# A graph network's neighbour sums: gathers in chunks of 128 edges, 36 wide matmuls per tile, relative node numbers in SBUF

### Which function is being tuned?

```python
h = max(layernorm(x), 0)
agg = segment_sum(h[src], dst)                      # neighbour sums
h1 = relu(agg @ W_rel + b_rel + h @ W_root)
i, f, g, o = split(h1 @ W_ih.T + b_ih + b_hh)
x = x + (sigmoid(o) * tanh(sigmoid(i) * tanh(g))) @ W_fc + b_fc
h = max(layernorm(x), 0)
s, m, cnt = segment_sum(edge, dst), segment_max(edge, dst), counts(dst)
h = concat([h, s, m or 0, s / max(cnt, 1), u])
x = x + relu(h @ W1 + b1) @ W2 + b2 + h_nodes       # h_nodes: the normalized nodes
```

### What does the change do?

The chunk of 128 consecutive edges replaces the unit of 1024. Source and destination tables are loaded once in chunks, transposed on TensorE and kept in SBUF; the loop loads no indices. GpSimd's gathers are unrolled: groups of 4 chunks go into a ring of 48 chunk slots. Each tile takes 36 chunks from a start read out of a table, in four pieces of nine one-hots and nine matmuls of 512 columns (both float16 halves at once); the slot of a chunk is worked out in a register. All 36 add up in one PSUM bank; VectorE adds the two halves and the table of sums is gone. The relative node numbers lie in SBUF as float16, one instruction per tile. In the prologue the coarse search goes to ScalarE, the low halves from GpSimd to VectorE, the seven groups' scales are worked out in two batches, and all groups of x have buffers of their own. ScalarE writes its second edge block transposed into a buffer of its own, from which VectorE sums it. A tile whose edges don't fit goes to a slower second pass, as before.

```diff
@@ constants
-UPI = 4
-RING = 4
+CPT = 32
+GR = 4
+RC = 48
+ST = 9
+KP = 4
+MARGIN = 4
+LANDED = (3, 5, 7, 9)
@@ GpSimd, main loop
-                for q in range(UPI):
-                    if q == 2 and T:
-                        gather_blocks(1, i - 1)
...
-                        pool.wait_ge(pair_done, ended(pool, u2 + 1) + (u2 + 1 + DONE0))
...
-                    for j in range(J):
-                        pool.indirect_dma_start(rows[q % 2][:, j, :], None, hsplit,
-                                                bass.IndirectOffsetOnAxis(ap=sidx[:, q, j:j + 1], axis=0)
-                                                ).then_inc(rows_in[q % 2], 16)
+            def granule(u):
+                if u > 0 and pieces_before(u) > pieces_before(u - 1):
+                    pool.wait_ge(piece_done, pieces_before(u))
+                if u >= GPT:
+                    pool.wait_ge(rows_in[u % GPT], u // GPT * (16 * GR))
+                for j in range(gathered(u)):
+                    pool.indirect_dma_start(rows[:, (u * GR + j) % RC, :], None, hsplit,
+                                            bass.IndirectOffsetOnAxis(ap=sidxT[:, u * GR + j:u * GR + j + 1], axis=0)
+                                            ).then_inc(rows_in[u % GPT], 16)
+            for i in range(NT):
+                for q in range(GPT):
+                    if q == GPT // 2 and i >= 1:
+                        gather_blocks(1, i - 1)
+                    granule(i * GPT + q)
+                gather_blocks(0, i)
+            gather_blocks(1, NT - 1)
@@ TensorE
-                    for j in range(J):
-                        for half in range(2):
-                            last = mm(acc[:, ds(bank, 1), 0:D], hot[:, ds(k, 1), :, j],
-                                      rows[q][:, j, half * D:(half + 1) * D], j + half == 0, j + half == J)
+            def piece(t, k, c):
+                pe.wait_ge(hot_ready, KP * t + k + 1)
+                if k == 0 and not first(t):
+                    pe.wait_ge(agg_ready, t)
...
+                for j in range(ST):
+                    slot = pe.snap((c + (ST * k + j)) % RC)
+                    last = mm(acc[:, :], hot[:, k, :, j], rows[:, ds(slot, 1), :].rearrange("p o d -> p (o d)"),
+                              k + j == 0, k == KP - 1 and j == ST - 1)
+                last.then_inc(piece_done, 1)
@@ VectorE
-                    ts(pdrel[:, ds(k, 1), :], dtab[:, ds(u * J, J)], tile_of(base, t), None, ALU.subtract
...
-                    tt(hot[:, ds(k, 1), :, :].rearrange("p o n j -> p (o n) j"), col8[:, :, :],
-                       pdrel[:, ds(k, 1), :].to_broadcast([P, P, J]), ALU.is_equal).then_inc(hot_ready, 1)
-                    add_sums(p)
+            def relative(t):
+                c = first_chunk(dve, t)
+                ts(drel_f, dtab[:, ds(c, KP * ST)], tile_of(base, t), None, ALU.subtract
+                   ).then_inc(drel_ready, 1)
+                dve.wait_ge(drel_ready, t + 1)
+            def one_hot(t, k):
+                if not first(t):
+                    dve.wait_ge(piece_done, KP * (t - 1) + k + 1)
+                tt(hot[:, k, :, :], colS[:, :, :], drels[:, k, :].unsqueeze(1).to_broadcast([P, P, ST]), ALU.is_equal
+                   ).then_inc(hot_ready, 1)
+            def sum_halves(n):
+                dve.wait_ge(piece_done, KP * n + KP)
+                if not first(n):
+                    dve.wait_ge(te_T, n)
+                copy(aggs[:, :], acc[:, D:2 * D]).then_inc(low_copied, 1)
+                dve.wait_ge(low_copied, n + 1)
+                tt(aggs[:, :], acc[:, 0:D], aggs[:, :], ALU.add).then_inc(agg_ready, 1)
@@ VectorE, prologue (raw_tables, tables, norms, low_half, place are new or regrouped)
+            HALF = 4
+            for g in range(NG):
+                stats(g)
+                coarse_out(g)
+                if g == 1:
+                    raw_tables()
+                if g == HALF - 1:
+                    norms(0, HALF)
+                if g >= 2:
+                    place(g - 2)
+                if g == 3:
+                    tables()
+                if g >= NG - 2:
+                    low_half(g - (NG - 2))
+            norms(HALF, NG)
...
```

More of the change, by code:

```diff
@@ L43 @@
 FAR = 10000000.0
-PAIRS = NU + NT
-assert NU == UPI * NT and NT % LNG == 0 and E % SB == 0
+assert NU == 4 * NT and NT % LNG == 0 and E % SB == 0 and RC % GR == 0
 def build(nc, x, src, dst, edge, wrel, brel, wroot, wih, bih, bhh, wfc, bfc, u0, w1, b1, w2, b2, out):
@@ L98, in build @@
         bnow = sb("bnow", [P, NR], u32)
-        tab = sb("tab", [1, NU + 2], i32)
+        ctab = sb("ctab", [1, 3 * 64], i32)
         flags = sb("flags", [1, 2], i32)
[L102 to L105, removed]
+        rows = sb("rows", [P, RC, 2 * D], f16)
+        hotb = sb("hot", [P, KP * P * ST], f16)
+        hot = hotb[:, :].rearrange("p (k n j) -> p k n j", k=KP, n=P)
+        drel = sb("drel", [P, KP * ST], f16)
+        colS = sb("colS", [P, P, ST], f16)
         xblk = [sb(f"xblk{r}", [P, K, F], f32) for r in range(NR)]
         xneg = sb("xneg", [P, K, F], f32)
+        xown = sb("xown", [P, K, F], f32)
         mask = sb("mask", [P, NR, K], f32)
@@ L142, in build @@
         wihf = Wih[:, :, :, :].rearrange("p k g m -> p (k g m)")
[L143 to L146, removed]
+        rowsf = rows[:, :, :].rearrange("p j n -> p (j n)").bitcast(f32)
+        hotf = hotb[:, :].bitcast(f32)
@@ L147, in build @@
+        xg = [group(rowsf, g * GX, f32) for g in range(NG - 1)] + [group(hotf, 0, f32)]
+        hg = [group(wihf, q * GX, f32) for q in range(3)]
+        hs = [group(W1h[:, :, :].rearrange("p k m -> p (k m)"), 0, f16),
+              group(W2[:, :, :].rearrange("p k m -> p (k m)"), 0, f16)]
         rs_s, nm_s = rcnt, hasany
-        SLOTS = 7
+        SLOTS = 14
         x0f = xblk[0][:, :, :].rearrange("p k f -> p (k f)")
-        fine = [x0f[:, q * SB:(q + 1) * SB].bitcast(i32) for q in range(SLOTS)]
@@ L151, in build @@
-        x1f = xblk[1][:, :, :].rearrange("p k f -> p (k f)")
-        ends_b = x1f[:, 0:NB // 2].bitcast(i16)
+        w1ef = W1e[:, :, :].rearrange("p k m -> p (k m)")
+        fine = [x0f[:, q * SB:(q + 1) * SB].bitcast(i32) for q in range(7)] + [
+            w1ef[:, q * SB:(q + 1) * SB].bitcast(i32) for q in range(7)]
+        NCB = -(-NCH // P)
+        TAIL = NCH - (NCB - 1) * P
+        x1f = xblk[1][:, :, :].rearrange("p k f -> p (k f)")
+        xownT = xown[:, :, :].rearrange("p k f -> p (k f)").rearrange("p (f k) -> p f k", k=K)
@@ L153, in build @@
+        xownf = xown[:, :, :].rearrange("p k f -> p (k f)")
+        raw = [w[:, 0:(NCB - 1) * P].rearrange("p (b c) -> p b c", c=P) for w in (x1f, xownf)]
+        raw_tail = [xownf[0:TAIL, 2000 + k * P:2000 + (k + 1) * P] for k in range(2)]
+        raw_t = [u32, i32]
+        mv_all = xownf[:, 1700:1700 + 2 * NT].rearrange("p (t s) -> p t s", s=2)
+        lna_all, lnb_all = xownf[:, 1800:1800 + NT], xownf[:, 1850:1850 + NT]
         giof = gio[:, :, :, :].rearrange("p g m n -> p (g m n)")
         zTf = zT[:, :, :].rearrange("p m n -> p (m n)")
+        hlTf = hlT[:, :, :].rearrange("p m n -> p (m n)")
@@ L155, in build @@
         junk = [giof[:, q * SB:(q + 1) * SB] for q in range(3)] + [zTf[:, q * SB:(q + 1) * SB] for q in range(2)] + [
[L156 to L160, removed]
+            hlTf[:, 0:SB]]
+        cjunk = [w[:, 0:NB // 2].bitcast(f16) for w in (x2, h2, ob)]
@@ L245, in tile_of, with first_chunk, redo_chunks, chunks_free @@
             return ap[:, ds(t, 1)]
[L247 to L260, removed]
+        def first_chunk(eng, t):
+            return eng.value_load(ctab[0:1, ds(t + 128, 1)], min_val=0, max_val=LAST - 1)
+        def redo_chunks(eng, t):
+            c0 = eng.value_load(ctab[0:1, ds(t, 1)], min_val=0, max_val=LAST - 1)
+            return c0, eng.value_load(ctab[0:1, ds(t + 64, 1)], min_val=2, max_val=LAST + 1)
+        def chunks_free(pieces):
+            t, k = divmod(pieces - 1, KP)
+            return CPT * t - MARGIN + (ST * (k + 1) if k < KP - 1 else CPT)
+        def pieces_before(u):
+            pieces = 0
+            while u * GR + GR > RC and chunks_free(pieces) <= u * GR + GR - 1 - RC:
+                pieces += 1
+            return pieces
+        def gathered(u):
+            return max(0, min(GR, LAST - u * GR))
         def schedule(body):
@@ L286, in _, with load_x @@
                          allow_slow_non_contiguous=True).then_inc(l_e, 16)
-            for g in range(2):
+            def load_x(g):
                 sp.dma_start(xg[g], x[g * LNG * P:(g + 1) * LNG * P, :].rearrange("(t p) d -> p t d", p=P)).then_inc(l_x[g], 16)
-            sp.dma_start(d32.rearrange("p (u j) -> p u j", j=J), dst.rearrange("(u p j) -> p u j", p=P, j=J)).then_inc(l_d, 16)
-            for q in range(UPI):
[L291 to L294, removed]
+            load_x(0)
+            load_x(1)
+            full = (NCB - 1) * P * P
```

(240 more changed lines are left out.)

258 lines of the change are left out of this document (101 added, 157 removed).

### What does the profiler show before the change?

The page is one execution under the profiler, slowest core; times in us unless marked ns, Lnnn a source line. Parts: engine busy times, 40 slices in busy tenths (PEclk is TensorE's granted clock), DMA queues, the critical chain, the costliest instruction groups (busy, mean ns, idle before and its releaser), DMA issues.

```text
span 2337.5 us, 59178 instructions
## 1 busy us (share of the span) xinstructions
PE 1973.0 (84%) x15756; PEld 1875.4 (80%) x15757; DVE 1846.3 (79%) x3115; ACT 1708.7 (73%) x5995; POOL 1679.3 (72%) x1741
## 2 busy tenths in 40 slices
PE   0025898999999999999989989999999999999897
PEld 0014898988898898888888888888889888888887
DVE  8935778878878888888888788788888888887883
ACT  2416687787777787887887877777878778778873
POOL 5677777777777777777777777777777777777730
PEclk9996999999999999999999999999999999999999
DMA  8657554454554455455455545544554544545530
GB/s 154 225 166 251 162 164 156 157 177 148 159 176 155 152 174 159 151 172 159 155 166 161 170 150 161 175 150 156 175 158 149 173 159 152 169 156 163 162 100 8
DMA packets 185620, 373.08 MB, mean 160 GB/s; under 512 B 87292, under 2 KB 120444, under 8 KB 175628
## 3 DMA queue, kind: packets, MB, share of 16 engines
q0 software_dynamic: 92512, 330.35, 44.7%
q1 hardware_dynamic: 85950, 35.58, 6.0%
q10 hardware_dynamic: 7120, 6.71, 0.9%
HBM read 389.48 MB, written 12.85 MB: 172 GB/s over the span
## 4 chain that ended last, share of the span: by engine, by line
DVE 42%; issue 30%; DVEq 18%; ACT 3%; POOL 3%; PE 3%; DMA 1%; POOLq 0%; ACTq 0%
DVE part L1062 11%; DVE xblk L1058 6%; DVEq L1042 4%; DVEq L249 4%; POOL rows L433 2%; DVEq L1033 2%; DVEq L1034 2%; DVE pv L1042 2%; DVE mask L1016 1%; DVE gio L1081 1%; DVE lnb L887 1%; DVEq L1037 1%; DVE part L1054 1%; ACT gio L573 1%; PE pB L676 1%
## 5 line engine op out<-in xcount | busy, mean ns | idle before, releaser
L433 POOL DMA_INDIRECT rows<-hsplit,sidx x1568 | 1499.8, 956 | 489.9 <-issue 450.8
L520 ACT ACTIVATE xneg<-xblk,neg 128x96 f32<-128x96 f32 x2940 | 842.6, 470 | 128.2 <-DMA xblk<-in_edge,bnow 86.7
L676 PE MATMUL acc<-rows,hot 128*128 128x256 f16 x3920 | 500.7, 285 | 179.5 <-DVE agg L1034 136.7
L676 PEld LDWEIGHTS acc<-rows,hot 128*128 x3920 | 446.9, 146 | 217.7 <-issue 200.7
L676 PE MATMUL pB<-h1T,Wih 128*128 128x128 f32 x4704 | 561.4, 278 | 6.9 <-issue 6.8
L676 PEld LDWEIGHTS pB<-h1T,Wih 128*128 128x128 f32 x4704 | 547.4, 195 | 15.2 <-issue 14.2
L1062 DVE TENSOR_REDUCE part<-xblk 128x96 f32<-128x2880 f32 x98 | 514.4, 5249 | 0.0
L533 ACT ACTIVATE xblk<-xblk,mask 128x96 f32<-128x96 f32 x1470 | 399.7, 361 | 0.0
L567 ACT ACTIVATE gio<-pB,gb 128x128 f32<-128x128 f32 x588 | 171.4, 362 | 265.0 <-PE pB L676 262.3
L1054 DVE TENSOR_REDUCE part<-xneg 128x96 f32<-128x2880 f32 x98 | 309.0, 3153 | 38.9 <-issue 15.9
L676 PE MATMUL pB<-featT,W1e 96*128 96x128 f32 x2352 | 282.6, 277 | 1.1 <-issue 0.2
(11 more groups left out here) (151 smaller groups left out, 1670.9 us busy)
## 6 DMA issues: line engine op xcount, KB each, us to landing
rows<-hsplit,sidx POOLq DMA_INDIRECT x1568
Wih<-in_x SPq DMA_DIRECT2D x7, 896.0 KB, 8.7
xa<-in_x SPq DMA_DIRECT2D x49, 128.0 KB
xf<-in_x SPq DMA_DIRECT2D x49, 128.0 KB
out<-ob SPq DMA_DIRECT2D x49, 128.0 KB
hsplit<-W ACTq DMA_DIRECT2D x4, 896.0 KB, 7.1
sidx<-in_src SPq DMA_DIRECT2D x196, 4.0 KB
Wih<-in_wih SPq DMA_DIRECT2D x3, 1024.0 KB, 5.9
```

Of the source, the lines that this page charges most:

```text
L433: pool.indirect_dma_start(rows[q % 2][:, j, :], None, hsplit, bass.IndirectOffsetOnAxis(ap=sidx[:, q, j:j + 1], axis=0)).then_inc(rows_in[ ...
L520: last = nc.scalar.activation(xnegT[:, :, k], xblk[r][:, k, :], ACT.Identity, bias=neg[:, r, k:k + 1])
L676: return nc.tensor.matmul(o, l, r, start=a, stop=b)
```

### How long did it take before?

| | before |
|---|---|
| median of 3 runs, us | 2337.36 |
| profiled execution, us | 2339.33 |
| its span, us | 2337.5 |
| PE busy, us (share) | 1973.0 (84%) |
| DVE busy, us (share) | 1846.3 (79%) |
| ACT busy, us (share) | 1708.7 (73%) |
| POOL busy, us (share) | 1679.3 (72%) |
| DMA moved | 373.08 MB, mean 160 GB/s |
| chain of work that ended last | DVE 42%, issue 30%, DVEq 18% |

### What did the forecast say?

The prediction took GpSimd's gathers to set the pace and summed 113 us to the first gather, 2080 of gathers, 10 of waits and 88 of drain to 2291 us, range 2250 to 2345.

### What happened to the run time?

Change in run time: -0.2%.

| | before | after |
|---|---|---|
| median, us | 2339.27 (12 runs) | 2333.74 (12 runs) |
| ratio, 95% interval | | 0.998 [0.9971, 0.9989] |
| span of the profiled execution, us | 2337.5 | 2331.3 |
| first gather of rows starts, us | 132.68 | 115.93 |
| PE / DVE / POOL busy, us | 1973.0 / 1846.3 / 1679.3 | 1949.3 / 1572.5 / 1674.2 |

A forecast was written before the change was run, and what follows sets the result against it.

The forecast's parts named there:

- the gathers set the pace: GpSimd's row gathers: one starts every 1.25 us, 0.95 of work and 0.30 of issue; with block gathers some 2088 us.
- gains elsewhere hide behind them: TensorE and VectorE: 10.2 us of matmuls per tile shrink and VectorE drops per-pair loops, buying slack, not time.
- the change leaves the gathers' pace alone: GpSimd's gathers: pace per gather unchanged by the change, which only removes five gathers, all of padding.
- the term of the stream: GpSimd's gathers after the first one starts: 2080 us plus 10 us of waits.
- the term of the drain: Kernel end: the last piece comes behind the preceding tile's matmuls, so the drain falls from 95 to 88 us.
- slack: Steady stretch: TensorE busy 456 and VectorE 408 of 500 us, so both were taken to have time to spare.
- shorter waits at the larger ring: GpSimd's waits in the stream: the ring of 48 slots should halve them, gaining about 10 us.
- The 21 us that the prediction booked as waits: GpSimd's stream before: 2109 us long against some 2088 us of gathers, so about 21 us lost to waits.
- the prologue: Before the first gather: fewer small packets, batched scales and coarse search on ScalarE start gathers about 20 us earlier, near 113.
- the register work for each matmul's slot: TensorE, strongest way to slower: 36 matmuls at 0.4 us or more mean 44.5 us per tile, about 2400 us; slower 0.13.

### Why was the prediction wrong?

The forecast was 2291 us, 2% faster; measured were 2333.74 against 2339.27 us. That the gathers set the pace, and that gains elsewhere hide behind them, was right. The step that failed is that the change leaves the gathers' pace alone: the term of the stream came out 24 us too short, and the term of the drain 13.

**The main cause: GpSimd issues one gather of 128 rows after another, without a gap, before and after.** Each costs 0.95 us of work and 0.30 us of issue, about 1.27 us with the odd stretched one, and 1563 or 1568 of them with 98 block gathers fill some 2110 us of the span in either kernel. That the compute gain would be hidden behind this stream was forecast, and two runs show it: with every second gather left out the kernel after takes 2094.38 us and the kernel before 2307.56 us, so the change does save 213 us behind the gathers (the deeper ring included), while with all gathers 5.5 us are left of it. With rows of half the size, but as many gathers, the time stays at 2334.77 us, so it is the number of instructions that counts and not the bytes.

**Overlooked: how little slack there was before.** The prediction read the time in which TensorE (44 of 500 us) and VectorE (92) were not busy as slack. With every second gather left out, the kernel before gave only 31 us of 2338.58. Busy time leaves out register and semaphore instructions; VectorE, its sequencer and "issue" make up 90% of the chain before, and 91% of it with half the gathers. So the gathers and VectorE's own chain ran at nearly the same pace, and that the gathers were the slower of the two was a closer call than the prediction made of it.

**Wrong: the term of the stream.** The prediction left the gathers' pace alone and took 20 us off the stream for removed padding and for shorter waits at the larger ring, 2090 us in all; it lasted from 115.93 us to the block gather at 2230.40 us, 2114 us. What was overlooked is the place of the relative node numbers. In PSUM they left a one-hot instruction one SBUF input; in SBUF it has two, and a gather that starts while such an instruction runs is held until shortly before its end (with 0.53 us of a one-hot left a gather took 0.40 us more). Four one-hots in a row, 3.03 us in every tile, stretch the gathers that start under them by 24.6 us between 200 and 2200 us, as in two of 1.32 and 1.17 us instead of 0.95. With the numbers back in PSUM (written by four small instructions instead of one) and all else as in the kernel after, the time is 2306.52 us and the gathers are busy 26 us less: this one move costs 27 us, five times what the whole change gains. The move itself bought nothing, as the one-hots take 816 ns from PSUM and 820 from SBUF.

The Trainium skill states it on the page "SBUF — State Buffer", section "Who interferes with whom": a VectorE instruction with two SBUF inputs contends with a GpSimd instruction that reads SBUF, and it is the order of issue that decides which one is blocked. The trace agrees for the gathers, which read their indices from SBUF (0.40 us more with 0.53 us of a one-hot left). It does not show the other direction: in the kernel before with its numbers in SBUF most one-hots start inside a gather, and they take 694 ns on average, against 688 with the numbers in PSUM.

The 21 us that the prediction booked as waits of GpSimd before, and halved for the larger ring, were for the most part no waits: 12.8 us between 200 and 2200 us were gathers stretched by other VectorE instructions with two SBUF inputs, and some 8 us of this stay after the change. The idle time before a gather fell from 0.31 to 0.30 us on average, some 7 us over the stream. With the numbers back in PSUM the stream took 2088 us against the forecast 2090, so without the one-hots' stretch the size was met, in part by luck.

**Wrong: the drain.** It was to lose 7 us, as the last piece of matmuls moves behind the preceding tile's. From the last gather it grew, from 95 to 102 us. From the second block of the tile before the last to the end it takes 115.6 us before, 116.6 after, and 116.8 with the numbers back in PSUM, where this block is

```profile
2189.48 1.00 POOL L425 DMA_INDIRECT xblk<-in_edge,bnow  x1 [0.30 <-issue]
```

So the end follows the edge blocks rather than the last gather of rows; no run changes the blocks alone, and this stays a reading of three traces. The five padding gathers that were dropped all stood behind that block: their 6 us came off the stream and were added to the drain.

**Right: the prologue.** The first gather was forecast at 113 us instead of 132.7, and started at 115.93. These 17 us are the whole gain, and the stream gave 9.5 of them back. Which of the changes in the prologue brought them no run shows.

**Right: that the register work for each matmul's slot would not turn the result.** The 36 wide matmuls are busy 429.1 / 1764 = 0.24 us each (they overlap; one lasts 0.39 us), 8.8 us per tile instead of 10.2; the prediction had put the point from which the kernel is slower at 0.4 us each.

In sum: 3 us were missed in the prologue, 24 in the stream (2114 against 2090) and 13 in the drain (101 from the block gather at 2230.40 us, against 88), which is the 40 us between the forecast and the span of 2331.3.

### What carries over to other kernels?

Where one engine issues at a fixed pace without a gap, only its instruction count, its start, what holds single instructions of it and what follows its last one can move the end, however much the others save; compute its count times its pace before anything else. That an engine is not busy is no proof of slack: here VectorE was not busy for 92 of 500 us, yet with half the gathers left out the kernel before gained only 31 us of 2338.58. Before an operand is moved from PSUM to SBUF, see whether the instruction then has two SBUF inputs, and whether GpSimd is issuing indirect DMAs beside it. What such instructions cost cannot be told from their busy time: four in a row, 3.03 us per tile, stretched the gathers by 24.6 us, and five of 0.69 us spread over a tile by 12 us, as most gathers that started under these found little of one left. Why they fell so is not shown.

### What did the runs show that was not expected?

A GpSimd gather is held at its start only: in the kernel before with its numbers in SBUF, 198 gathers inside which a one-hot started kept their length (0.001 us more on average), and of those that started under one, with 0.11 us or less of a one-hot left at its start a gather lost 0.02 us at most. And the pace of a gather of 128 rows, 0.96 + 0.30 us, is the same for rows of 512 and of 1024 B (963 and 961 ns on average). A one-hot takes as long with its second input in PSUM (816 ns) as in SBUF (820).
